# Cross-attention of a DiT block on eight cores: K and V quarters spread over the heads, weight loads queued behind the K stacks

## What was changed

- The seven pieces of K and V of batch 1 that were put whole behind single heads (three before head 0, four at heads 8 to 14) now go in quarters: one quarter (3 matmuls) behind each of the heads -7 to 20, K first, V last.
- K of the last eight heads of batch 1 has high and low buffers of its own (k_hi_late, k_lo_late), so ScalarE no longer waits there for an earlier stack to land. Their place is where W_cproj and the weights of mod 4 lay, so these load after the last stack; mod 5 lies in v0's place.
- MLP weights 0 and 1, mod 5, W_cproj, mod 4 and MLP weights 2 to 7 are loaded after the last K stack.
- The high halves of MLP weights 0 to 3 are made on ScalarE at heads 21 to 28, the low halves two heads later; those of 4 to 7 are made during LN(x2) (high) and at the start of the MLP (low).
- The products mod 4 and mod 5 go from heads 5 and 17 into LN(x2), between the transposes there.
- The rows of the negated maxima (NT) leave bank 7 for an unused part of bank 3, PV stands before NT in a head, x2back uses banks 0 and 1, and the sums have 8 buffers.
- At the start, the short last tile of a context is loaded and its statistics are taken first, the high half of the first V piece is multiplied before the low half is waited for.

```diff
 CT = len(TILES)
+ORDER = [CT - 1] + list(range(CT - 1))
 HALF_AT = (0, 360)
...
-LATE_LOW = ["v"] + list(range(8, MC))
+LATE_LOW = ["v"] + list(range(MC))
 LEAD = 7
 UNITS = B * FC
 SELF_UNITS = 2 * FC
 HEADS = UNITS * HPF
 SUMS = (0, 1, 2)
-SUM_BUFFERS = 6
+SUM_BUFFERS = 2 * HPF
...
-    load("cproj", "mod4")
-
-    filler = {-7: keys(1, 1, 1), -5: values(1, 4), -3: values(1, 5),
-              8: keys(1, 2, 0), 10: keys(1, 2, 1), 12: keys(1, 3, 0), 14: keys(1, 3, 1),
-              5: [("mod", 4)], 7: [("modturn", 4)], 17: [("mod", 5)], 19: [("modturn", 5)],
-              28: [("cproj", 0)], 30: [("cproj", 1)]}
-    stacks = {HPF * f + HPF - 1: [("kstack", 1, f)] for f in range(FC)}
-    loads = {3: [0, 1], 6: ["mod5"], 16: [2, 3], 18: [4, 5], 20: [6, 7]}
-    splits = {10: 0, 12: 1, 20: 2, 21: 3, 23: 4, 25: 5, 27: 6, 29: 7}
+
+    filler = (keys(1, 1, 1) + [x for f in (2, 3) for half in range(2) for x in keys(1, f, half)] + values(1, 4) + values(1, 5))
+    stacks = {HPF * f + HPF - 1: ("kstack", 1, f) for f in range(FC)}
+    loads = {16: [0, 1], 17: ["mod5"], 18: ["cproj", "mod4"], 21: [2, 3, 4, 5, 6, 7]}
+    highs = {21: (0, 0), 22: (0, 1), 23: (1, 0), 24: (1, 1), 25: (2, 0), 26: (2, 1), 27: (3, 0), 28: (3, 1)}
+    later = {28: [("cproj", 0)], 30: [("cproj", 1)]}
     blocks = {HPF * (u + 1) + 1: u for u in range(UNITS - 1)}
 
     for h in range(-LEAD, HEADS):
@@ -129,45 +127,55 @@
             s.append(("M", m))
             if m % HPF == HPF - 1:
                 s.append(("NTsplit", m // HPF))
-        if h < 0:
-            s += filler.get(h, [])
-        else:
+        if h >= 0:
             s.append(("TS", h))
             if h - 1 in blocks:
                 s.append(("ca", blocks[h - 1]))
+        if h in blocks:
+            s.append(("PV", blocks[h]))
         if (h + 3) % HPF == 0 and 0 <= (h + 3) // HPF < UNITS:
             s.append(("NT", (h + 3) // HPF))
-        if h in blocks:
-            s.append(("PV", blocks[h]))
-        if h >= 0:
-            s += filler.get(h, [])
-        s += stacks.get(h, [])
+        if filler:
+            s.append(filler.pop(0))
+            if filler and filler[0][0] in "KV":
+                s.append(filler.pop(0))
+        s += later.get(h, [])
+        if h in stacks:
+            s.append(stacks[h])
         for n in loads.get(h, []):
             s.append(("load", n))
-        if h in splits:
-            split(splits[h])
+        if h in highs:
+            s.append(("high",) + highs[h])
+        if h - 2 in highs:
+            s.append(("split",) + highs[h - 2])
+    assert not filler
     load(8, 9)
     s += [("PV", UNITS - 1), ("ca", UNITS - 1), ("cproj", 2), ("cproj", 3)]
     load(10, 11, 12, 13, 14, 15)
-    s += [("x2turn", 0), ("x2turn", 1), ("x2_ln",), ("x2back", 0), ("x2back", 1)]
+    s += [("x2turn", 0), ("x2turn", 1), ("mod", 4)]
+    high(4)
+    high(5)
+    s += [("x2_ln",), ("modturn", 4), ("mod", 5)]
+    high(6)
+    high(7)
+    s += [("x2back", 0), ("x2back", 1), ("modturn", 5)]
 
     ahead = 3
     for c in range(ahead):
         s.append(("hid", c))
         if c > 0:
             s.append(("hid_low", c - 1))
-    high(8)
-    split(8)
-    high(9)
+    for c in range(4, 7):
+        split(c)
     for c in range(MC):
         s.append(("out", c))
         if c + ahead < MC:
             s.append(("hid", c + ahead))
         if c + ahead <= MC:
             s.append(("hid_low", c + ahead - 1))
-        if 10 <= c + 8 < MC:
+        if c + 8 < MC:
             high(c + 8)
-        if 9 <= c + 7 < MC:
+        if c + 7 < MC:
             split(c + 7)
     s.append(("final",))
     return s
@@ -186,19 +194,19 @@
 
 PIECES = [s for s in PLAN if s[0] in ("T", "K", "V", "mod", "modturn", "xturn", "aturn", "xback")]
 PIECE_BANKS = {"start": (0, 1, 6, 7), "self": (6, 7), "turn": (4, 6, 7), "norm": (5, 6, 7, 2, 3, 6),
-               "gap": (6, 7), "lead": (6, 2, 6), "cross": (7,)}
+               "gap": (6, 7), "cross": (7,), "tail": (7, 6)}
 
 
 def phase(x):
 
     if x[0] in ("mod", "modturn"):
-        return "start" if x[1] < 2 else "self" if x[1] < 4 else "cross"
+        return "start" if x[1] < 2 else "self" if x[1] < 4 else "tail"
     if x[0] == "K":
-        return "self" if x[1] == 0 else "norm" if x[2:] == (0, 0) else "gap" if x[2:] in ((0, 1), (1, 0)) else "lead" if x[2] == 1 else "cross"
+        return "self" if x[1] == 0 else "norm" if x[2:] == (0, 0) else "gap" if x[2:] in ((0, 1), (1, 0)) else "cross"
     if x[0] == "T":
         return "start" if x[1] == 0 else "turn"
     if x[0] == "V":
-        return "start" if x[1] == 0 else "norm" if x[2] < 3 else "gap" if x[2] == 3 else "lead"
+        return "start" if x[1] == 0 else "norm" if x[2] < 3 else "gap" if x[2] == 3 else "cross"
     return {"xturn": "start", "aturn": "self", "xback": "norm"}[x[0]]
 
 
@@ -211,16 +219,6 @@
     BEFORE[_s] = _last.get(BANK_OF[_s])
     _last[BANK_OF[_s]] = _s
     LAST_OF[_p, BANK_OF[_s]] = _s
-
-
-NT_BEFORE = {s: sum(x[0] == "NT" for x in PLAN[:PLAN.index(s)]) for s in PIECES if phase(s) == "cross"}
-PIECE_BEFORE = {}
-_piece = None
-for _s in PLAN:
-    if _s in NT_BEFORE:
-        _piece = _s
-    elif _s[0] == "NT":
-        PIECE_BEFORE[_s] = _piece
 
 
...
     mem = region("kv_place", 2 * 4096 + 4 * S * 2 + 2 * 2 * S + 16,
-                 [x for n in ("v", "k") for x in ((f"w{n}_hi", w2k, F32R), (f"w{n}_lo", w2k, F32R))]
+                 [x for n in ("k", "v") for x in ((f"w{n}_hi", w2k, F32R), (f"w{n}_lo", w2k, F32R))]
                  + [("c_hi", [P, FC, S], F32R), ("c_lo", [P, FC, S], F32R), ("k_hi", [P, 2, S], F32R), ("k_lo", [P, 2, S], F32R)],
-                 [x for n in ("v", "k") for x in ((f"w{n}_gap", w2k, F32), (f"w{n}_raw", w2k, F32))],
+                 [x for n in ("k", "v") for x in ((f"w{n}_gap", w2k, F32), (f"w{n}_raw", w2k, F32))],
                  slot_layout(range(8), "lo"), slot_layout(range(8), "raw"))
-    mem.update(region("v0_place", CT * D, [("v0", [P, CT, D], F32)]))
+    mem.update(region("v0_place", CT * D, [("v0", [P, CT, D], F32)], [("mod5_raw", w2k, F32)]))
     mem.update(region("stack_place", NH * S, [(f"mod{m}_raw", w2k, F32) for m in range(4)], [("k_stack", [ROWS, NH, S], F32R)],
                       slot_layout(range(8, 13), "lo"), slot_layout(range(8, 13), "raw")))
     mem.update(region("qkv_place", CT * D + NH * T, [(f"w{n}_raw", w2k, F32) for n in ("q", "sk", "sv")],
                       [("v1", [P, CT, D], F32), ("q_stack", [ROWS, NH, T], F32R)],
                       slot_layout(range(13, 16), "lo"), slot_layout(range(13, 16), "raw")))
     mem.update(region("proj_place", 4096, [("wproj_raw", w2k, F32), ("wqc_raw", w2k, F32)],
-                      [("wcproj_raw", w2k, F32), ("mod4_raw", w2k, F32)], [("mod5_gap", w2k, F32), ("mod5_raw", w2k, F32)]))
+                      [("k_hi_late", [P, 2, S], F32R), ("k_lo_late", [P, 2, S], F32R)],
+                      [("wcproj_raw", w2k, F32), ("mod4_raw", w2k, F32)]))
...
+    nt_rows = bank[STACK:ROWS, 3, 3 * N:4 * N]
+    k_hi_late, k_lo_late = mem["k_hi_late"], mem["k_lo_late"]
+
+    def k_parts(bt, f):
+        hi, lo = (k_hi_late, k_lo_late) if (bt, f // 2) == (1, 1) else (k_hi, k_lo)
+        return hi[:, f % 2, :], lo[:, f % 2, :]
+
+    M_BANKS, TS_BANK, PV_BANK = (0, 4), 2, 6
+    CPROJ_BANK, X2_BANK = (0, 1, 4, 5), (0, 1)
 
...
+    def weights_high(pe, name):
+
+        pe.wait_ge(sm["w_hi"], NTH_ROUND[("split", name, 1)])
+
...
-                for t, (at, rows) in enumerate(TILES):
+                for t in ORDER:
+                    at, rows = TILES[t]
                     sp.dma_start(c_raw[bt][0:rows, t, :], dram["ctx"][bt, at:at + rows, :]).then_inc(
                         ctx0_landed[t] if bt == 0 else ctx1_landed, 16)
             elif isinstance(n, int):
-                if n < 2:
-                    sp.wait_ge(sm["v_mm"], 2 * CT)
-                elif n < 8:
+                if n < 8:
                     sp.wait_ge(sm["k_mm"], 4 * FC)
-                    sp.wait_ge(sm["v_mm"], 2 * CT)
+                    if n >= 2:
+                        sp.wait_ge(sm["v_mm"], 2 * CT)
                     if n >= 6:
-                        sp.wait_ge(k_landed[1][2], K_DMAS)
-                        sp.wait_ge(k_landed[1][3], K_DMAS)
+                        sp.wait_ge(k_landed[1][0], K_DMAS)
+                        sp.wait_ge(k_landed[1][1], K_DMAS)
                 elif n < 13:
                     sp.wait_ge(sm["ts_mm"], 2 * HEADS)
                 else:
@@ -435,12 +445,11 @@
                     sp.wait_ge(sm["cpv_mm"], UNITS)
                 sp.dma_start(w(n, "raw")[:], dram["w_mlp"][n]).then_inc(landed[n], 16)
             else:
-                if n == "mod4":
-                    sp.wait_ge(sm["qc_mm"], FC)
+                if n in ("mod4", "cproj"):
+                    sp.wait_ge(k_landed[1][2], K_DMAS)
+                    sp.wait_ge(k_landed[1][3], K_DMAS)
                 elif n == "mod5":
```

(94 more changed lines are left out.)

## The program it belongs to

```python
c_proj = silu(c) @ W_mod + b_mod
shift_a, scale_a, gate_a, shift_m, scale_m, gate_m = split(c_proj, 6)
x_norm = ln(x) * (1 + scale_a) + shift_a
q, k, v = heads(x_norm @ W_qkv + b_qkv)                      # self-attention, 100 x 100
x = x + gate_a * (softmax(q @ k.T * scale) @ v @ W_proj + b_proj)
q_c = heads(ln(x) @ W_qc + b_qc)
k_c, v_c = heads(ln(context) @ W_kvc + b_kvc)                # 722 keys of each batch
x = x + (softmax(q_c @ k_c.T * scale) @ v_c @ W_cproj + b_cproj)
x_norm2 = ln(x) * (1 + scale_m) + shift_m
x = x + gate_m * (gelu(x_norm2 @ W_mlp1 + b_mlp1) @ W_mlp2 + b_mlp2)
```

## Where the time went without the edit

| what | value |
|---|---|
| time, median of 3 runs | 290.14 us (287.76 to 290.54) |
| profiled execution | 289.45 us; span of its slowest core, core 0, 287.6 us |
| spans of the eight cores | 277.8 to 287.6 us, granted clock 0.949 to 0.915 |
| busy: PE, weight load, VectorE, ScalarE, GpSimd | 245.2, 217.7, 148.2, 110.9, 61.8 us |
| chain that ended last | PE 68%, VectorE 11%, DMA 8%, SyncE queue 6%, ScalarE 4% |
| TS matmuls, 192 | 315 ns each; one head's exponentials are two of 418 ns |
| maxima on VectorE, 32 | 906 ns each |
| MLP high halves on ScalarE, 32 | 618 ns each |

### Profiler output for the unedited kernel

How to read it: one execution, slowest core, us unless ns; L and a number is a source line. 1 busy time by engine, 2 the same in 40 slices (tenths; PEclk the granted TensorE clock), 3 DMA queues, 4 the chain that set the end, 5 groups by cost and what they waited for, 6 DMA issues and landing times.

```text
span 287.6 us, 5338 instructions; the slowest of 8 cores (277.8 to 287.6 us)
## 1 busy us (share of the span) xinstructions
PE 245.2 (85%) x2074; PEld 217.7 (76%) x2074; DVE 148.2 (52%) x348; ACT 110.9 (39%) x240; POOL 61.8 (21%) x63
## 2 busy tenths in 40 slices
PE   0047999999999999999989986999879945999992
PEld 0045778658999997998779886988769835999992
DVE  2399310047566547432574655256932266668645
ACT  2042232145444432232144554245845304657630
POOL 0030000028100000000023323433854602125500
PEclk9999999999999999999975998679755985999999
DMA  6999999100065556106704599046700391000001
GB/s 153 280 336 361 333 304 312 71 0 0 2 144 131 82 141 142 27 15 156 285 9 108 125 312 193 23 103 211 285 2 0 137 389 63 0 2 0 0 2 57
DMA packets 13598, 38.09 MB, mean 132 GB/s; under 512 B 2790, under 2 KB 4966, under 8 KB 11758
## 3 DMA queue, kind: packets, MB, share of 16 engines
q1 hardware_dynamic: 13142, 37.64, 44.5%
q10 hardware_dynamic: 432, 0.11, 0.2%
HBM read 26.95 MB, written 0.41 MB: 95 GB/s over the span
## 4 chain that ended last, share of the span: by engine, by line
PE 68%; DVE 11%; DMA 8%; SPq 6%; ACT 4%; issue 2%; DVEq 0%; ACTq 0%
PE bank L273 8%; SPq L456 6%; PE bank L704 5%; PE bank L523 5%; PE bank L525 4%; PE bank L524 4%; DMA c_raw<-in_ctx_dram 4%; PE bank L787 4%; PE bank L280 4%; PE bank L539 3%; PE bank L721 3%; PE bank L679 3%; PE bank L540 3%; PE bank L541 3%; DMA k_stack<-k_lo 3%
## 5 line engine op out<-in xcount | busy, mean ns | idle before, releaser
L1228 POOL TENSOR_TENSOR sums<-probs 128x300 f32<-128x300 f32 x32 | 27.3, 856 | 111.3 <-ACT probs L901 111.2
L704 PEld LDWEIGHTS bank<-q_stack,k_stack 104*128 104x128 f32 x192 | 31.1, 234 | 5.0 <-ACT probs L901 2.3
L901 ACT ACTIVATE probs<-bank 128x300 f32<-128x300 f32 x64 | 24.7, 418 | 23.5 <-PE bank L704 22.0
L704 PE MATMUL bank<-q_stack,k_stack 104*128 104x100 f32 x192 | 32.0, 315 | 1.6 <-ACT probs L901 1.4
L1108 DVE TENSOR_REDUCE neg_top<-bank 100x1 f32<-100x724 f32 x32 | 28.5, 906 | 8.8 <-PE bank L679 8.7
L1209 POOL TENSOR_TENSOR mlp_lo<-mlp_raw,mlp_hi 128x512 fp32r<-128x512 f32 x16 | 20.7, 1315 | 23.1 <-ACT mlp_hi L809 23.1
L512 PE MATMUL bank<-identity,c_raw 128*128 128x128 f32 (+1 forms) x48 | 8.5, 339 | 19.3 <-DVE c_raw L977 18.1
L1025 DVE SCALAR_TENSOR_TENSOR k_lo<-bank,bias,k_hi 128x362 fp32r<-128x362 f32 (+1 forms) x16 | 9.5, 594 | 27.0 <-ACT k_hi L834 27.0
L539 PE MATMUL bank<-c_hi,wk_hi 128*128 128x362 f32 (+1 forms) x64 | 22.3, 349 | 0.6 <-ACT v L827 0.4
L512 PEld LDWEIGHTS bank<-identity,c_raw 128*128 128x128 f32 (+1 forms) x48 | 7.4, 184 | 19.7 <-issue 18.1
L679 PE MATMUL bank<-k_stack,q_stack 96*100 96x362 f32 x64 | 19.3, 394 | 3.5 <-DMA k_stack<-k_lo 2.4
(11 more groups left out here) (148 smaller groups left out, 507.2 us busy)
## 6 DMA issues: line engine op xcount, KB each, us to landing
mlp_raw<-in_w_mlp_dram SPq DMA_DIRECT2D x16, 512.0 KB, 6.7
mod_raw<-in_w_chunks_dram SPq DMA_DIRECT2D x6, 1024.0 KB, 19.0
k_stack<-k_hi SPq DMA_DIRECT2D x64, 90.2 KB, 2.4
k_stack<-k_lo SPq DMA_DIRECT2D x32, 90.2 KB, 2.2
c_raw<-in_ctx_dram SPq DMA_DIRECT2D x10, 256.0 KB, 6.1
wv_raw<-in_w_chunks_dram SPq DMA_DIRECT2D x1, 1024.0 KB, 14.3
wq_raw<-in_w_chunks_dram SPq DMA_DIRECT2D x1, 1024.0 KB, 21.4
wsk_raw<-in_w_chunks_dram SPq DMA_DIRECT2D x1, 1024.0 KB, 24.3
```

Source lines behind the costliest of these rows:

```text
L704: mm = pe.matmul(bank[0:n, TS_BANK + t // 3, (t % 3) * N:(t % 3 + 1) * N], k_stack[:, head, at_t:at_t + n], q_stack[:, head, cols(bt)], st ...
L1228: pool.tensor_tensor(sums[:, h % SUM_BUFFERS], p[:, 0:3, :], p[:, 3:6, :], ALU.add).then_inc(sm["sum_done"], 1)
```

## On the chip

The edit saved 4.3% of the run time.

| | before | after |
|---|---|---|
| time, median | 289.4 us (287.76 to 290.54) | 276.94 us (276.04 to 277.17) |
| ratio after / before | | 0.957, 95% interval 0.951 to 0.962 |
| span of the slowest core in the profile | 287.6 us (core 0) | 274.2 us (core 5) |
| spans of the eight cores | 277.8 to 287.6 us | 267.5 to 274.2 us |

The change made the kernel 12.5 us faster; 281 us was forecast, 273 to 288 us as the range.

What follows compares the result with a forecast made beforehand. TensorE, busiest in cross-attention, was taken to lose time by standing idle and by a low clock. The terms 11.5 - 2.5 - 0.3 + 0.3 = 9.0 us gave 281 us, 273 to 288 us in 8 of 10 cases.

Steps and rivals of the forecast that it cites:

- the forecast for cross-attention: Cross-attention: 11.5 us gained from idle time and clock on TensorE, less 2.5 us for late weights.
- Half of the 13.3 us lost to the clock comes back: Four cross-attention stretches at granted clocks 0.50 to 0.72: full clock worth up to 13.3 us, half of it expected back.
- 5 us of 6.4 us idle come back: Cross-attention: PE idle 3.65 us in 162 to 178 and 2.76 us in 200.5 to 210.5; about 5 us regained.
- A K stack lands late because weights are queued among it: Cross-attention: last copies of a K stack landed 7.45 us after issue, with 2 MB of weight loads queued among them.
- ScalarE waited 3.57 us for an MLP weight: Later than the late K stack: ScalarE said to wait 3.57 us for an MLP weight ahead of exponentials, making a gap.
- Weights that come late cost 2.5 us: Heads 21 to 28: 7 MB of weights land after the last K stack; ScalarE wait and cold PE cost 2.5 us.
- The reordered first tiles are worth at most 0.3 us: Start of the kernel: the reordered first tiles gain at most 0.3 us.
- The mod products in LN(x2) cost nothing, more work on ScalarE there 0.3 us, the MLP keeps its length: LN(x2), 5.9 us idle PE: mod products free, four more high chunks on ScalarE may cost 0.3 us; MLP length unchanged.
- The chance of ending slower: Late weights hold up ScalarE's exponentials 6 us or more, half clock without filler, gaps remain: 293 us; over 1% slower 0.08.

## Review

### Why the forecast came out right, and which of its steps did not

The forecast was 281 us, 9.0 us faster; measured were 276.9 us, 12.5 us faster. The main cause of the gain is cross-attention, where each head from -7 to 20 now has a quarter of a K or V piece and TensorE stays at its full clock up to the late heads. From the first row maxima to LN(x2) the median core's TensorE was busy for 86.5 us before and 76.4 us after, at a mean clock of 0.84 and 0.92. With whole pieces put back and nothing else, the changed kernel took 282.7 us, 5.8 us more; with the MLP weights in time, the same step back cost 8.7 us (271.5 to 280.2 us). The second cause is the load order of the context tiles at the start, together with a first V piece that begins on its high half: 284.9 us against 289.1 on the kernel before, 4.2 us. The third is that weight loads no longer run among the K stacks. Loads, halves and the mod 5 product moved later alone on the kernel before took 282.8 us, 6.3 us less than 289.1. In the change little of that is left: all of it but the quarters took 282.7 us, only 2.2 us less than the start alone, since the change also pays 5.4 us for weights that come too late. These steps, 4.2, 2.2 and 5.8 us, add up to 12.2 of the 12.5 us.

That the forecast for cross-attention came close is partly luck. It was 11.5 us of gain less 2.5 us for late weights, 9.0 us; the median core got 8.2 us shorter. Without the late weight it would have been 14.7 us (95.9 to 81.2), and the weight cost 6.5 of them (81.2 to 87.7): both terms were too small, and the errors nearly cancelled. The start, forecast at 0.3 us and worth 4.2, is more than the 3.5 us by which the sum was off.

- **"Half of the 13.3 us lost to the clock comes back": too small.** Before, the granted clock was 0.68 (148 to 162 us) and 0.65 (178 to 187 us) on core 0; after, it is 1.00 from 133.5 to 188 us on core 5. An estimate, busy time by what the clock lacks of 1.00: from the first row maxima to LN(x2) it is 17.1 us before (89.74 by 0.19) and, stretch by stretch, 4.4 us after (6.03 by 0.28, 2.77 by 0.50 and 12.82 by 0.10). So some 12 to 13 us came back, not 6.6.
- **"5 us of 6.4 us idle come back": did not happen.** In the same stage TensorE was idle for 9.9 us before and 13.1 us after on these cores, 10.6 and 11.2 us on the median core. The old gaps gave way to one new one, in front of the late MLP weight. With the MLP weights loaded first the median core was idle for 6.4 us.
- **"A K stack lands late because weights are queued among it": right, but it cost less than the landing time.** Its last copy took 7.45 us in the chain of the kernel before, 2.14 us after. On the same core TensorE had waited 2.4 us for it and ScalarE 3.8 us:

```profile
ACT k_hi L834 <- DMA k_stack<-k_lo: 3.8, 1, 3.8
...
PE bank L679 <- DMA k_stack<-k_lo: 2.4, 1, 2.4
...
ACT mlp_hi L809 <- DMA mlp_raw<-in_w_mlp_dram: 1.3, 1, 1.3
```

- **"ScalarE waited 3.57 us for an MLP weight": misread.** 3.57 us is the time from issue to landing; ScalarE waited 1.3 us of it (last row above), and 1.0 to 2.7 us on the other cores.
- **"Weights that come late cost 2.5 us": half of what it was.** In the profile of the slowest core ScalarE waited 6.0 us for the third MLP weight and TensorE 6.5 us for the exponentials behind it, and the clock was 0.50 in the 4 us after the hole. With the same bytes in another order, MLP weights ahead of the modulation weights, the kernel took 271.5 us, 5.4 us less.
- **"The reordered first tiles are worth at most 0.3 us": missed by more than ten times.** The two edits at the start alone took 284.9 us against 289.1, 4.2 us less. Without the order of the tiles, with only the first V piece begun on its high half, it was 289.1 against 289.3 us, nothing measurable. The sign was in the kernel before: VectorE had waited 3.40 us for the last tile, the short one. The row of the timeline:

```profile
14.44 0.69 DVE L963 BATCH_NORM_STATS2 stats_c<-c_raw 82x6 f32<-82x512 f32 x1 [3.40 <-DMA c_raw<-in_ctx_dram]
```

- **"The mod products in LN(x2) cost nothing, more work on ScalarE there 0.3 us, the MLP keeps its length": 1.0 us in all.** From the first transpose to the first MLP product it is 9.2 us before (232.75 to 241.97) and 9.5 us after (218.19 to 227.65), as forecast. But from the transpose to the end it is 55.0 us before and about 56.0 us after on all eight cores. On six of them the low clock lasts longer. In the chain of the kernel before (first fence) and after (second fence), the wide MLP matmuls that follow:

```profile
245.37 0.38 PE bank L280
245.75 0.17 PE bank L281
245.91 0.21 PE bank L280
```

```profile
232.69 0.38 PE bank L278
...
233.23 0.38 PE bank L278
...
233.78 0.38 PE bank L278
```

  Before, they drop from 0.38 to 0.21 us about 4 us after the MLP began; after the change they are still at 0.38 us 6 us after it. On the other two cores the second MLP product begins on time, but the end comes no sooner. There the chain runs through four low halves that VectorE makes at the start of the MLP, where the change put them (core 4):

```profile
230.63 3.51 DVE mlp_lo L1033 x4
```

  So a higher clock alone would not have given the 1.0 us back. Which of the moved steps costs it was not tested.
- **The chance of ending slower (0.08)** was tied to late weights at ScalarE holding up exponentials for 6 us and more, with the old gaps still there. The wait came, 6.0 us on the slowest core and 3.0 to 7.0 us over all; the higher clock up to that point carried it.

What stays open: the late K buffers were not tried alone. In the order of the program the quarters put K pieces ahead of the heads that free the earlier stacks, so that ScalarE would stand before a stack whose turn comes only later; the buffers belong to the quarters, and every run with whole pieces kept them. Nor is it known how much of the 8.2 us the larger sums buffer and the moved maxima rows have. About 2 us of it are the mod products, which only moved.

### What to carry to other kernels

Where TensorE's clock falls, spread the filler work thin instead of putting it in blocks: equal small pieces, one in each step of the loop, kept the clock up and were worth 5.8 to 8.7 us here, though TensorE stood no less. When loads are pushed behind something urgent, put them in the order of their first use: the same bytes in the wrong order held up an in-order ScalarE and cost 5.4 us. Read the wait, not the landing time, when a late transfer is priced: a K stack that landed after 7.45 us had held TensorE for 2.4 us. And look at the very first wait: a short, oddly sized tile that landed last held the whole kernel, and loading it first, with one small edit that alone gave nothing measurable, was worth about 4 us.

### What the runs showed of the hardware

- **A load of 82 rows is slower than one of 128.** The short context tile, 164 KB, issued last, landed 11.34 us after its issue, in the chain of the kernel before; the full tiles of 256 KB around it took 4.0 to 7.5 us, 6.1 in the median. Issued first, with the two edits at the start alone, VectorE had it 7.1 us after its issue (0.74 to 7.87 us, core 0), where a full tile issued first had been ready within 4.4 us (0.74 to 5.14 us); the full tiles behind it then took 7.8 to 9.5 us. So it is slower in either place, and what its early issue gains is that the last tile lands sooner. The chain's row:

```profile
3.08 11.34 DMA c_raw<-in_ctx_dram
```

  The Trainium skill, page "DMA: Bandwidth & Descriptors", section "Why a DMA increments its semaphore by 16 and not by 1", says that a DMA is spread over the largest number of engines up to 16 that divides the slowest dimension of both its sides. For 82 rows that would be 2, an estimate by that page. The slower landings fit that; no run here changed the number of rows alone.
- **Low clock after a wait, again and again.** Behind the 6.5 us wait of the PE the granted clock was 0.50 from 200 to 204 us, and six TS matmuls took 1.44 us instead of 0.57. The Trainium skill, page "TensorE: Matmul & The Clock Gate", section "HAM oscillation — how this bites in real kernels", describes this pattern, a wait for data after which the next matmuls run at half rate; this trace agrees, with a wait of 6.5 us and a clock of 0.50 behind it. Two clock levels fit the matmuls of the start too: those of 512 columns followed each other at 0.43 us, then at 0.23 us.
- **The granted clock can read 1.00 where the matmuls say otherwise.** In the kernel before, 24 to 34 us reads 1.00 on core 0 while the first twelve V matmuls of 512 columns followed each other at 0.43 us and the next at 0.23 us. Near the start of a span the spacing of equal matmuls is the better witness.
